# Attention scores in fp32 row strips, reordered instruction lists, and softmax sums on VectorE

## The diff under test

Scores become plain fp32 products of K=32: four heads' rows lie on four strips of 32 partitions, each strip writes a PSUM bank of its own, and 16 such products make four groups at once. The split of q and k into high and low parts goes away. The four score banks are filled twice in a step, each time after the exponentials of all four groups in them are done. The values product takes 512 columns at a time instead of 128. The Wo sums and the routed block have one bank each instead of two, so their halves follow one another. The lists of all engines are ordered anew, with most units of the Wo product late in the step. ScalarE's exponentials no longer accumulate the row sums; VectorE adds them from the probabilities before it takes the reciprocal.

```diff
-        B_S, B_PT, B_PV, B_O, B_X = 0, 2, 3, 4, 6
+        B_S, B_PT, B_PV, B_O, B_X = 0, 4, 5, 6, 7
-        AT = [0, 3, 5, 7, 8, 10, 12, 14, 16]
+        AT = [0, 2, 3, 4, 4, 5, 8, 12, 16]
...
                 def sums(i, s):                                  # VectorE
                     dve.wait_ge(s_exp, n + 1)
+                    wait(dve, s_pn, n, 1, -1)
+                    V.tensor_reduce(rsum[:, (s - 1) % 2, :], pr[:, (s - 1) % 2, :, :], AX.X, ALU.add).then_inc(s_sum, 1)
+                    dve.wait_ge(s_sum, n + 1)
                     V.reciprocal(rsum[:, (s - 1) % 2, :], rsum[:, (s - 1) % 2, :]).then_inc(s_rc, 1)
-                def low_q(i, j, bank): ...
-                def low_k(i, j, bank): ...
...
                 def body(z):                                     # VectorE, per slot s
+                        if s % 4 == 0 and z.has(s, 1):
+                            sums(i, s)
+                        if s == 0 and z.lora:
+                            residual(i - 2, 1)
+                        if s == 6 and z.wo:
+                            residual(i - 1, 0)
+                        if s == 0 and z.rest:
+                            finish(i - 1, 1)
                         if z.core:
                             maxima(i, s)
-                        if z.has(s, 1):
+                        if s % 4 and z.has(s, 1):
                             sums(i, s)
                         if s == 0 and z.lora:
-                            residual(i - 2, 1)
                             stats(i)
...
+                def scores(i, h):                                # TensorE
+                    pe.wait_ge(s_ke, i + 1)
+                    pe.wait_ge(s_qe, 2 * i + h + 1)
+                    wait(pe, s_exp, i, NG, 4 * h)
+                    for gi in range(4):
+                        for jj in range(4):
+                            rows = slice(32 * jj, 32 * jj + 32)
+                            last = M(ps[:, B_S + jj, gi * T:(gi + 1) * T], qT[rows, h, gi, :], kT[rows, h, :], start=True, stop=True)
+                    last.then_inc(s_sc, 1)
-                    M(out, qh, kh, start=True, stop=False)
-                    M(out, qh, kl, start=False, stop=False)
-                    M(out, ql, kh, start=False, stop=True).then_inc(s_sc, 1)
...
                 def values(...)
-                    for n in range(s - 4, s - 2):
-                            last = M(ps[rows, B_PV, cols], vk[:, half, rows], pT[:, n % 4, jj, :], start=True, stop=True)
+                        last = M(ps[rows, B_PV, :], vk[:, half, rows], pT[:, jj, :, :].rearrange("p j t -> p (j t)"), start=True, stop=True)
...
                 def body(z):                                     # TensorE, per slot s
+                        if s == 1 and z.core: ... transpose_q(i, 1)
+                        if s == 4 and z.ahead: ... transpose_q(i + 1, 0)
+                        if s % 4 == 0 and z.core:
+                            scores(i, s // 4)
+                        if s in (2, 3) and z.lora:
+                            transpose_xn(i, s - 2)
+                        if s == 2 and z.wo or s == 6 and z.core:
+                            values(i, s, z.core, z.ahead)
+                        if s == 4 and z.lora:
+                            routes(i)
                         if z.has(s, 2):
                             probsT(i, s)
+                        if s == 0 and z.rest:
+                            update(i - 1, 1)
+                        if s == 6 and z.lora:
+                            transpose_wh(i)
+                        output(i, units)
+                        if s == 7 and z.lora:
+                            update(i, 0)
...
                 def exps(i, g):                                  # ScalarE
                     for j in range(4):
-                        last = A(pr[:, g % 2, j, :], ps[:, B_S + g % 2, j * T:(j + 1) * T], ACT.Exp, bias=mx[:, g % 2, j:j + 1], scale=-1.0,
-                                 accum_out=rsum[:, g % 2, j:j + 1])
+                        last = A(pr[:, g % 2, j, :], ps[:, B_S + g % 4, j * T:(j + 1) * T], ACT.Exp, bias=mx[:, g % 2, j:j + 1], scale=-1.0)
```

More of the change, by code:

```diff
@@ L618, in core_phase @@
         s_wht = sem("s_wht"); s_whe = sem("s_whe"); s_whl = sem("s_whl"); s_upl = sem("s_upl"); s_up = sem("s_up"); s_out = sem("s_out2")
-        UNITS = [(half, 4 * part + kk) for part in range(2) for half in range(2) for kk in range(4)]
-        AT = [0, 3, 5, 7, 8, 10, 12, 14, 16]
+        UNITS = [(half, kc) for half in range(2) for kc in range(KC)]
+        AT = [0, 2, 3, 4, 4, 5, 8, 12, 16]
         STEPS = C + 2
@@ L666, in _ @@
                 load_qk(0, 0)
+                load_qk(0, 1)
                 sp.dma_start(mask[:, :], d["mask"]).then_inc(d_c, 16)
@@ L669, in _ @@
                 sp.dma_start(route[:, :], d["L0_ffn_route_w"]).then_inc(d_a, 16)
-                load_qk(0, 1)
                 load_v(0, 0)
@@ L682, in body @@
                         load_h(i - 1)
+                    if z.ahead:
+                        sp.wait_ge(s_tq, 2 * i + 2)
+                        load_qk(i + 1, 1)
                     if z.core:
-                        wait(sp, s_pv, i, 4, 0)
+                        wait(sp, s_pv, i, 2, 0)
                         load_v(i, 1)
                     if z.ahead2:
-                        sp.wait_ge(s_tk, 2 * i + 3)
+                        sp.wait_ge(s_tk, i + 2)
                         load_qk(i + 2, 0)
                     if z.ahead:
-                        sp.wait_ge(s_pv, 4 * i + 2)
+                        sp.wait_ge(s_pv, 2 * i + 1)
                         load_v(i + 1, 0)
@@ L727, in maxima @@
                 def maxima(i, g):
-                    dve.wait_ge(s_sc, i * NG + g + 1)
-                    tile = ps[:, B_S + g % 2, :].rearrange("p (h k) -> p h k", k=T)
+                    dve.wait_ge(s_sc, 2 * i + g // 4 + 1)
+                    tile = ps[:, B_S + g % 4, :].rearrange("p (h k) -> p h k", k=T)
                     V.tensor_tensor(tile, tile, mask[:, :].unsqueeze(1).to_broadcast([P, 4, T]), ALU.subtract).then_inc(s_msk, 1)
@@ L774, in residual @@
                     dve.wait_ge(s_wo, c * 2 + half + 1)
-                    V.tensor_tensor(h3[:, bass.ds(c, 1), w], ps[:, B_O + half, :], h0[:, w], ALU.add).then_inc(s_res, 1)
+                    V.tensor_tensor(h3[:, bass.ds(c, 1), w], ps[:, B_O, :], h0[:, w], ALU.add).then_inc(s_res, 1)
                 def stats(i):
@@ L805, in choose, with finish @@
                                     rw[:, :].unsqueeze(2).to_broadcast([P, E, R]), ALU.mult).then_inc(s_wh, 1)
[L807 to L812, removed]
+                def finish(i, half):
+                    w = slice(half * 512, half * 512 + 512)
+                    dve.wait_ge(s_up, i * 2 + half - 3)
+                    o = h3[:, bass.ds(i - 2, 1), w]
+                    V.tensor_tensor(o, ps[:, B_X, :], o, ALU.add).then_inc(s_out, 1)
                 def body(z):
@@ L838, in body @@
                             low_output(i - 1, 1)
-                        if s == 4 and z.lora:
+                        if s == 5 and z.lora:
                             choose(i)
[L841 to L844, removed]
+                        if s == 7 and z.lora:
+                            low_wh(i)
                         if s == 7 and z.core:
@@ L847, in body @@
                         if s == 7 and z.lora:
[L848 to L852, removed]
+                            finish(i, 0)
+                        if s == 7 and z.final:
+                            finish(i, 1)
                 dve.wait_ge(d_c, 32)
@@ L874, in adapters, with transpose_q, transpose_k @@
                             nc.tensor.transpose(ps[:, bank, 0:P], upr[:, kc, :, :].rearrange("p e r -> p (e r)"), ident[:, :]).then_inc(s_str, 1)
-                def transpose_q(i, j, bank):
+                def transpose_q(i, j):
                     pe.wait_ge(d_qk[j], 32 * i + 32)
                     for gi in range(4):
-                        last = nc.tensor.transpose(ps[:, B_X + bank, gi * P:(gi + 1) * P], q[:, j, gi * P:(gi + 1) * P], ident[:, :])
+                        last = nc.tensor.transpose(ps[:, B_PV, gi * P:(gi + 1) * P], q[:, j, gi * P:(gi + 1) * P], ident[:, :])
                     last.then_inc(s_tq, 1)
[L882 to L892, removed]
-                    M(out, qh, kh, start=True, stop=False)
-                    M(out, qh, kl, start=False, stop=False)
-                    M(out, ql, kh, start=False, stop=True).then_inc(s_sc, 1)
+                def transpose_k(i):
+                    pe.wait_ge(d_qk[1], 32 * i + 32)
+                    pe.wait_ge(s_qe, 2 * i + 1)
+                    for j in range(2):
+                        last = nc.tensor.transpose(ps[:, B_PV, j * P:(j + 1) * P], k[:, j, :], ident[:, :])
+                    last.then_inc(s_tk, 1)
+                def scores(i, h):
[7 more added lines that the diff above has]
```

(163 more changed lines are left out.)

29 lines of the change are left out of this document (8 added, 21 removed).

## What the kernel has to compute

```python
# L0_attn: 32 heads of 32, 8 key/value heads, T = 128, per chunk
att   = einsum('bhgqd,bhkd->bhgqk', qg, k) / sqrt(32)
att   = where(causal, att, -inf)
probs = softmax(att, axis=-1)
ctx   = einsum('bhgqk,bhkd->bhgqd', probs, v)
h     = h + ctx_joined @ Wo
# L0_ffn: top-1 of 8 experts, rank 16
xn = layernorm(h)
h  = h + einsum('bser,eor->bso', (one_hot(top1) * logit) * (xn @ A), Bw)
```

## The kernel as it stood

| | |
|---|---|
| time, median of 3 (lowest to highest) | 1367.84 us (1367.27 to 1373.89) |
| the profiled execution's own time | 1366.02 us |
| its span in the profile | 1364.2 us |
| TensorE matmuls, busy | 1224.7 us (90%) |
| VectorE, busy | 856.4 us (63%) |
| ScalarE, busy | 584.5 us (43%) |
| GpSimd, busy | 478.5 us (35%) |
| mean granted TensorE clock | 0.931 |

### One profiled run, no edit

The page is one execution under the profiler, slowest core; times in us unless marked ns, Lnnn a source line. Parts: engine busy times, 40 slices in busy tenths (PEclk is TensorE's granted clock), DMA queues, the critical chain, the costliest instruction groups (busy, mean ns, idle before and its releaser), DMA issues. The chain is left out here.

```text
span 1364.2 us, 20530 instructions
## 1 busy us (share of the span) xinstructions
PE 1224.7 (90%) x6747; PEld 958.3 (70%) x6747; DVE 856.4 (63%) x1862; ACT 584.5 (43%) x1837; POOL 478.5 (35%) x535
## 2 busy tenths in 40 slices
PE   2289999999937999999999999958999998799998
PEld 2268888888824777777777777744666765688887
DVE  5777776777436777777777777646456412544442
ACT  6464344433127776767776776612222211000000
POOL 0555444544212323232332222318556410222220
PEclk8579999999978999999999999977999975799999
DMA  7112222222471211111211111115100000011111
GB/s 239 46 62 81 97 101 101 81 97 101 114 155 44 67 40 39 49 40 38 63 40 38 41 48 31 34 13 153 44 19 22 24 31 16 32 47 46 46 46 47
DMA packets 76657, 84.26 MB, mean 62 GB/s; under 512 B 26498, under 2 KB 53636, under 8 KB 76468
## 3 DMA queue, kind: packets, MB, share of 16 engines
q1 hardware_dynamic: 76596, 83.49, 19.9%
HBM read 54.11 MB, written 29.36 MB: 61 GB/s over the span
## 5 line engine op out<-in xcount | busy, mean ns | idle before, releaser
L704 POOL TENSOR_TENSOR pr<-pr,rsum 128x512 f32<-128x512 f32 x128 | 133.2, 1040 | 312.3 <-DVE rsum L737 312.3
L1062 ACT ACTIVATE pr<-ps,mx 128x128 f32<-128x128 f32 x512 | 181.1, 377 | 12.0 <-DVE mx L732 12.0
L458 PE MATMUL ps<-whi,xhi 128*128 128x512 f32 x384 | 152.2, 396 | 0.6 <-DVE xlo L281 0.6
L460 PE MATMUL ps<-whi,xlo 128*128 128x512 f32 x384 | 150.7, 392 | 0.0
L459 PE MATMUL ps<-wlo,xhi 128*128 128x512 f32 x384 | 150.6, 392 | 0.0
L730 DVE TENSOR_TENSOR ps<-ps,mask 128x512 f32<-128x512 f32 x128 | 89.4, 699 | 86.8 <-PE ps L895 86.3
L1056 ACT ACTIVATE pT<-ps 128x512 f32<-128x512 f32 x128 | 77.2, 603 | 124.3 <-PE ps L902 123.6
L201 POOL TENSOR_TENSOR qkv<-qkv,rp 128x512 f32<-128x512 f32 (+1 forms) x48 | 65.8, 1371 | 160.6 <-DVE rp L304 159.8
L1062 ACT ACTIVATION_READ_ACCUMULATOR pr<-ps,mx 128x1 f32 x512 | 111.8, 218 | 0.0
L928 PE MATMUL ps<-wohi,ohi 128*128 128x512 f32 x256 | 101.6, 397 | 2.8 <-DVE uplo L756 1.6
L1731 PE MATMUL ps<-weffhi,xhi 128*128 128x512 f32 x256 | 102.4, 400 | 1.4 <-DVE xlo L1677 1.4
(11 more groups left out here) (280 smaller groups left out, 2762.6 us busy)
## 6 DMA issues: line engine op xcount, KB each, us to landing
qkv_out<-qkv SPq DMA_DIRECT2D x48, 256.0 KB, 2.0
s4d_out<-ST SPq DMA_DIRECT2D x16, 512.0 KB, 3.2
x<-s4d_out SPq DMA_DIRECT2D x16, 512.0 KB, 3.3
q<-qkv_out SPq DMA_DIRECT2D x32, 256.0 KB, 2.5
h<-s4d_out SPq DMA_DIRECT2D x16, 512.0 KB, 4.0
out<-o SPq DMA_DIRECT2D x16, 512.0 KB, 2.6
wraw<-in_L_attn_Wq SPq DMA_DIRECT2D x1, 4096.0 KB, 18.6
woraw<-in_L_attn_Wo SPq DMA_DIRECT2D x8, 512.0 KB, 12.4
```

The lines of the kernel that those rows point to most:

```text
L458: M(out, xhi[:, k, :], whi[:, k, n], start=(k == 0), stop=False)
L460: last = M(out, xlo[:, k, :], whi[:, k, n], start=False, stop=(k == KC - 1))
L704: G.tensor_tensor(tile, tile, rsum[:, (s - 1) % 2, :].unsqueeze(2).to_broadcast([P, 4, T]), ALU.mult).then_inc(s_pn, 1)
L1062: last = A(pr[:, g % 2, j, :], ps[:, B_S + g % 2, j * T:(j + 1) * T], ACT.Exp, bias=mx[:, g % 2, j:j + 1], scale=-1.0, accum_out=rsum[:, g ...
```

## Forecast, written ahead of the run

The order of work was to bind: a 14 us first half plus a 15.7 us second made about 29.8 us a step, as long as now; fourteen steps add 3 us, handovers 5, giving 1375 us, range 1328 to 1412.

## Measured

Slower: a run takes 4.1% more time than it did.

The changed kernel took 1426.03 us (median, 1423.56 to 1428.92) beside 1370.05 us of the kernel before: the ratio is 1.0407, with a 95% interval of 1.0371 to 1.0444. It is slower by about 56 us. Its profiled execution took 1425.45 us, with a span of 1423.7 us and a mean granted clock of 0.902.

What follows compares the result with a forecast made beforehand.

Steps and rivals of the forecast that it cites:

- save some 4 us a step: TensorE in a loop step: wider values products and overlapping strips cut its need by some 4 us, to about 25.5 us.
- a stall of 5 us: First half of a step: TensorE, with about 9 us of work, stalls some 5 us as second scores await the fourth group's exponentials.
- the length of the first half: First to second scores: VectorE's finishes, sums, mask-and-reduce pairs, statistics and normalising, then four exponentials, 14 us together.
- such handovers between engines: Whole loop: handovers add another 5 us, beside 3 us from fourteen longer steps.
- the strips: Scores on TensorE: if row strips overlap as column strips do, 32 instructions take 1.1 us, twice a step, 2.3 us.
- the second half: Second scores to next step's first: twelve Wo units (8.2 us) and scores, routes, transposes, values and update (7.5), 15.7 us.
- the sums: Eight row sums a step on VectorE, 0.69 us each; VectorE at some 24 us stays below TensorE, so they alone do not bind.
- then four exponentials: End of the first half: after VectorE's mask-and-reduce pairs and sums, four overlapping exponentials of 0.38 us take 1.3 us.
- the clock: Loop now at full clock: stalls could lower the granted clock and cost more; no size given.

## Afterwards

### Why the prediction was wrong

The prediction was 1375 us, about as fast as before, with slower as the likeliest outcome (0.47). A step of the loop is cut in two by its two sets of scores. TensorE would save some 4 us a step and lose them in the first half in a stall of 5 us, because the second scores wait for the exponentials of all four groups. A stall there was, but a longer chain sets it. What failed was the length of the first half, put at 14 us: it is 16.46 us at full clock and 18.0 us on average. The main cause is where the transposes of `xn`, the normalised rows, stand in TensorE's list. With them put behind the transposes of the probabilities and nothing else changed, the kernel took 1385.5 us instead of 1426.0, and the first half 15.4 us. The prediction had a term for such handovers between engines, 5 us for the whole loop with no row behind it; one of them alone is 2.7 us in a step.

**Right: the strips.** Thirty-two score instructions on strips of 32 rows were expected in 1.1 us; they took 1.11 us. The Trainium skill, in "TensorE: Matmul & The Clock Gate", section "Why this matters for your kernels", says that small-K products on separate row groups run concurrently, and this trace agrees that they overlap: 35 ns from one instruction of 128 columns to the next here, against about 120 ns for the full 128-row instructions of 136 columns of the routed block, 16 of which took 1.95 us. TensorE's saving was smaller than expected. The one step at full clock, 32.25 us less 6.03 us in which TensorE is idle, leaves 26.2 us of work, against 29.0 before (29.6 less 0.6): 2.8 us saved, not 4. The prediction's own halves, about 9 and 15.7 us, add up to 24.7 us of work and not to its 25.5; measured, the first half holds 10.4.

**Right: the second half.** From the second scores to the next step's first it was put at 15.7 us and took 15.8.

**Right, as far as it went: the sums.** The row sums on VectorE were said not to bind, with VectorE at some 24 us a step; it is busy for 24.7 us in the step at full clock. With the sums put back on ScalarE's accumulator the changed kernel took 1441.4 us, slower than the 1426.0 us with them: the first half got 0.6 us shorter, but the lower clock reached into the second, which got 1.7 us longer. Yet the sums are not free: moved alone in the kernel before, they cost 29 us, where VectorE then was busy for 36.1 of 40 us. In the changed kernel five of the eight sums of a step lie outside VectorE's unbroken stretch of the first half. Three lie in it, and without them the fourth group's extremes were ready about 1.5 us earlier, which did not bring the second scores forward in the step that was compared.

**Wrong: "then four exponentials", right behind the last mask-and-reduce pair.** The prediction let ScalarE start the fourth group's exponentials as soon as VectorE had the extremes. The extremes came when expected, 12.5 us after the first scores (the terms ahead of them add up to 12.8). This is what VectorE and then ScalarE did in the step whose scores started at 629.16 us (timelines of the changed kernel, each of one engine):

```profile
637.42 0.81 DVE L777 TENSOR_SCALAR xn<-H,mv,rs 128x1024 f32 x1
...
641.00 0.69 DVE L731 TENSOR_REDUCE mx<-ps 128x4 f32<-128x512 f32 x1
```

```profile
640.64 0.60 ACT L1050 ACTIVATE pT<-ps 128x512 f32<-128x512 f32 x1 [2.77 <-PE ps L888]
641.13 1.14 ACT L1056 ACTIVATE pr<-ps,mx 128x128 f32<-128x128 f32 x4
642.13 0.62 ACT L1024 ACTIVATE xT<-ps 128x512 f32<-128x512 f32 x1
642.61 0.64 ACT L1034 ACTIVATE ohi<-ps 128x512 fp32r<-128x512 f32 x1
643.94 0.60 ACT L1050 ACTIVATE pT<-ps 128x512 f32<-128x512 f32 x1 [0.69 <-PE ps L888]
644.43 1.14 ACT L1056 ACTIVATE pr<-ps,mx 128x128 f32<-128x128 f32 x4
```

The last extremes are ready at 641.69; the exponentials that need them start at 644.43, 2.7 us late. In ScalarE's list they stand behind the eviction of pT, the transposed probabilities; that waits for TensorE's transposes of the probabilities; those stand behind the transposes of `xn`, which wait for VectorE's normalising at 637.42, and for the second half of `xn` also for ScalarE's eviction of its first half, since the routed block now has one bank. The exponentials also wait for the same transposes by a semaphore of their own: the probabilities have two buffers, and the fourth group's go where the second's were. Each engine waits for work that another has not reached. Of TensorE's 6.03 us of idle time in this half, 4.96 us stand ahead of the transposes of `xn`, a wait that the prediction did not have, and 0.87 us ahead of the second scores, where it had put the whole stall. That this is the main cause is shown: the move of these transposes alone takes back about 41 of the 56 us.

**Named as a risk, not in the sum: the clock.** The prediction said that stalls could lower the granted clock. Busy time and clock of the changed kernel around the idle time of another step (the stretch and its length; TensorE's matmuls and weight loads, VectorE, ScalarE and GpSimd, busy us and instructions; the clock; DMA share and GB/s):

```profile
802.00:804.00 2.00, 0.00 (x0) 0.00 (x0) 1.97 (x5) 1.25 (x4) 0.74 (x2) 0.99 0.42 145
804.00:806.00 2.00, 0.83 (x4) 0.71 (x4) 1.93 (x5) 0.67 (x3) 1.55 (x1) 0.50 0.00 0
806.00:808.00 2.00, 2.00 (x10) 0.20 (x8) 1.93 (x5) 0.00 (x0) 0.75 (x1) 0.50 0.00 0
808.00:810.00 2.00, 2.00 (x11) 1.58 (x7) 0.49 (x1) 0.78 (x3) 0.29 (x1) 0.50 0.12 33
810.00:812.00 2.00, 1.07 (x7) 0.60 (x6) 1.00 (x3) 1.83 (x6) 0.13 (x1) 0.80 0.00 0
```

TensorE does nothing from 802 to 804 us and is granted 0.50, the lower of its two levels (1.2 GHz), from 804 to 810 us, where the transposes lie that everyone waits for; after that busy stretch the clock rises again, to a mean of 0.80 from 810 to 812 us. This first half lasted 18.3 us. The same page of the Trainium skill ("TensorE: Matmul & The Clock Gate", section "What's actually happening") has it that "the default state is throttled, and activity releases the throttle"; these rows agree. With eleven added products put into the idle time the first halves were 16.46 us in nearly every step and the kernel took 1407.8 us, 18 us less. This cost hangs on the same stall: eight such products added to the move of the transposes gained 6.5 us in the loop and nothing in the total, since a later stage took 5.7 us longer.

Per step the account closes: 2.8 us less work, about 5.4 us more idle time of TensorE (6.03 less 0.6) and 1.5 us for the clock (18.0 less 16.46) make 4.1 us, and a step went from 29.6 to 33.8 us. Beside the predicted 29.8 us a step, the late exponentials make 2.5 us (16.46 less 14) and the clock the other 1.5.

**What stays open.** With the transposes of `xn` moved and eight products added in TensorE's idle time a step still lasts 30.7 us, 1.1 more than before, although TensorE has less to do (26.2 us and 1.8 for the added products, against 29.0). The clock is 1.00 there. TensorE idles for 2.6 us a step (17.9 us in seven steps), half of it for divided probabilities from GpSimd. With the transposes moved TensorE hardly has a gap in the second half, yet leaving out 2.05 us of its products shortened that half by 0.69 us only, since the probabilities came no earlier. So the chain through VectorE and GpSimd is nearly as long as TensorE's list. Whether the sums lengthen that chain once the transposes are moved was not tried; putting them back was timed only in the unmoved order. Nor was a second bank for the routed block tried by itself.

### What to carry to other kernels

When engines run ordered lists, price a stage by following what stands ahead of each instruction on its own engine, and not only the data it needs: transposes that were needed only in the second half of a step, two places too early in TensorE's list, cost about as much here (41 us) as the work that the change saved (2.8 us in each of some 14 steps). An idle stretch of TensorE can cost twice: where the clock fell, the next four transposes, for which others waited, took 1.11 us instead of 0.65. And the price of a piece of work depends on the order around it: the same sums cost 29 us in one order, and in the other taking them off VectorE made the kernel no faster.

### What the runs showed of the hardware

The same idle time did not always lower the clock: TensorE waited 3.45 us for `xn` in the step at 629 us, and the clock stayed at 1.00, and 3.45 us in the step at 796 us, and it fell to 0.50.

GpSimd's division of a 128x512 tile takes 1.04 us; in the kernel before all 62 of one long stretch did. In the changed kernel it took 1.55 us once in each step, where it runs beside VectorE's 128x1024 normalising (804.38 to 805.93 us beside 804.22 to 805.03). The Trainium skill, "GPSIMD Engine Reference", section "1. Specifications", says that the two engines share SBUF interfaces, with contention in some modes of VectorE; the traces agree. In the kernel before, and in the same kernel with the sums alone moved to VectorE, no division of that stretch ran beside a normalising, and all 62 and 58 of them took 1.04 us; where the two overlap, the division took about 0.51 us longer each time.

A gain of 6.5 us in one stage vanished in a later one whose code was the same: the stage that merges the weights took 149.0 us in one run, at a mean granted clock of 0.89, and 154.7 us in the other, at 0.85, with TensorE busy throughout in both. In the kernel before it took 152.8 us. A small gain should be read from its stage, not only from the total.
